# Gates placed around a scan, and logits placed ahead of a gather, in a fused decoder kernel

### Which function is being tuned?

```python
# state-space block: x is (16, 128, 128), inner width 256, 16 states
dt = softplus(dt_in @ W_dt + b_dt)
def step(h, inp):
    x_t, dt_t, B_t = inp
    h = h * exp(dt_t[:, :, None] * A) + dt_t[:, :, None] * B_t[:, None, :] * x_t[:, :, None]
    return h, h.sum(axis=2)
y = (scan(step) + x_conv * D) * silu(z)
return y @ W_out
# mixture: 64 experts x 32 slots = 2048 logits for each of 16 x 128 tokens
logits = (einsum('tzd,ed->tze', x, phi_w) + phi_b).reshape(t, z, 64, 32)
Dw = softmax(logits, axis=3)
C  = softmax(logits, axis=2)
X_tilde = einsum('tznp,tzd->npd', Dw, x)
...
Y = einsum('tznp,npH->tzH', C, Y_tilde)
```

### Which lines change?

The two gates of the finished group stood behind the next group's second scan. Now the first stands ahead of the next group's first scan, and the second right behind that scan. In the routing, TensorE now does the second half of a tile's logits directly behind the first half, and the gather after both.

```diff
             def group(g, par):
                 for q in range(4):
+                    if q == 0 and not (num(g) and g == 0):
+                        gate(g - 1, 0)
                     scan(g, q, 0, 0)
+                    if q == 0 and not (num(g) and g == 0):
+                        gate(g - 1, 1)
...
                     if not (num(g) and g == 0):
-                        if q == 0:
-                            gate(g - 1, 0)
-                            gate(g - 1, 1)
                         if q == 1:
                             block_stats(g - 1, 1 - par)
...
             for t in range(NT + 1):
                 if t + 1 < NT:
                     logits_A(t + 1)
+                    logits_B(t + 1)
                 if t > 0:
                     gather_slots(t - 1)
-                if t + 1 < NT:
-                    logits_B(t + 1)
```

### Where does the old version spend its time?

One profiled execution on the slowest core, in us unless ns is written; L12 is line 12 of the kernel. 1 busy time (PEld: TensorE's weight loads), 2 busy tenths in 40 slices (PEclk: granted clock), 3 DMA queues, 4 the chain that ended last, 5 costly groups with the idle time before them and its releaser, 6 DMA issues.

```text
span 993.3 us, 15932 instructions
## 1 busy us (share of the span) xinstructions
PE 832.1 (84%) x5330; PEld 495.5 (50%) x5330; DVE 759.7 (76%) x1127; ACT 531.3 (53%) x1050; POOL 571.8 (58%) x518
## 2 busy tenths in 40 slices
PE   6948898988799994788888957999759876888987
PEld 2313343433476752222232326999546664666765
DVE  3765989989898973789889965999446878489935
ACT  2656755755387872666667744112112233588862
POOL 0336978876244433589979986777224443144433
PEclk9978999999999997788879988999777985899999
DMA  4300000000000000000000014010100000000001
GB/s 115 85 1 0 1 0 0 1 1 0 16 21 17 18 1 1 0 1 0 1 0 0 0 43 129 1 53 1 33 1 0 0 4 6 6 11 7 6 2 43
DMA packets 23346, 15.55 MB, mean 16 GB/s; under 512 B 9225, under 2 KB 19694, under 8 KB 23166
## 3 DMA queue, kind: packets, MB, share of 16 engines
q1 hardware_dynamic: 22862, 14.35, 5.4%
q10 hardware_dynamic: 432, 0.53, 0.1%
HBM read 13.81 MB, written 1.05 MB: 15 GB/s over the span
## 4 chain that ended last, share of the span: by engine, by line
PE 33%; DVE 27%; issue 17%; POOL 16%; ACT 5%; DMA 1%; DVEq 1%; ACTq 0%; POOLq 0%; SPq 0%
POOL slots L509 4%; PE bank L1571 4%; POOL spare L522 4%; POOL arena L514 3%; DVE X L1033 3%; DVE arena L1103 3%; PE bank L1671 2%; DVE arena L1175 2%; PE bank L1718 2%; DVE spare L1103 2%; DVE slotsT L1103 2%; ACT arena L809 2%; POOL spare L526 2%; DVE lnst L1021 2%; PE bank L1644 2%
## 5 line engine op out<-in xcount | busy, mean ns | idle before, releaser
L439 POOL TENSOR_TENSOR arena<-slots,arena 128x2048 f32<-128x2048 f32 x16 | 72.1, 4524 | 36.6 <-ACT slots L759 23.6
L1740 PE MATMUL bank<-phiT,xT 128*128 128x512 f32 x128 | 79.7, 709 | 11.0 <-ACT xT L857 11.0
L707 ACT ACTIVATE bank<-arena 128x508 f32<-128x508 f32 (+1 forms) x128 | 83.2, 686 | 9.0 <-DVE slotsT L1103 3.7
L1175 DVE TENSOR_REDUCE arena<-bank 128x8 f32<-128x960 f32 x64 | 73.6, 1151 | 17.5 <-PE bank L1644 14.8
L514 POOL TENSOR_TENSOR arena<-slotsT,mxp 128x2048 f32<-128x2048 f32 x16 | 72.5, 4529 | 19.1 <-DVE mxp L1244 19.1
L1103 DVE TENSOR_TENSOR_SCAN arena<-bank,arena 128x1024 f32<-128x1024 f32 x32 | 71.8, 2276 | 14.4 <-ACT bank L707 12.0
L1766 PE MATMUL bank<-slots,X 128*128 128x512 f32 x128 | 72.7, 720 | 8.6 <-POOL slots L509 8.5
L809 ACT COPY arena<-bank 120x512 f32<-120x512 f32 x128 | 68.9, 593 | 18.2 <-PE bank L1671 18.0
L1177 DVE TENSOR_TENSOR arena<-bank,arena 128x960 f32<-128x960 f32 x64 | 74.1, 1158 | 2.2
L489 POOL TENSOR_TENSOR arena<-arena,hm 128x480 f32<-128x480 f32 x32 | 31.6, 987 | 70.0 <-ACT arena L828 70.0
L1671 PE MATMUL bank<-ident,arena 128*120 128x128 f32 x512 | 67.7, 276 | 1.3 <-ACT arena L809 1.3
(11 more groups left out here) (267 smaller groups left out, 2210.4 us busy)
## 6 DMA issues: line engine op xcount, KB each, us to landing
rC<-in_ctx SPq DMA_DIRECT2D x32, 60.0 KB, 1.8
arena<-in_x SPq DMA_DIRECT2D x4, 256.0 KB, 2.8
arena<-in_c_decay SPq DMA_DIRECT2D x1, 1024.0 KB, 4.9
rC<-in_mask_Bx1xSxS_ik SPq DMA_DIRECT2D x16, 60.0 KB, 1.9
out<-X SPq DMA_DIRECT2D x3, 256.0 KB, 2.3
arena<-in_L_attn_W_in ACTq DMA_DIRECT2D x1, 256.0 KB, 3.5
arena<-in_L_attn_conv_w ACTq DMA_DIRECT2D x1, 256.0 KB, 4.2
arena<-in_L_ffn_W_fc SPq DMA_DIRECT2D x1, 256.0 KB, 3.2
```

The costliest lines, as they stand in the source:

```text
L707: ins = A(bank[:, 2 * hf + i, :].rearrange("p (j n) -> p j n", j=GT)[:, :, 1:P], dt_all[:, c, ds(GW * g, GW)].rearrange("p (j n) -> p j n" ...
L1175: RED(m.rearrange("p b h n -> p b (h n)"), s, AX.X, ALU.max).then_inc(a_max, 1)
L1740: MM(bank[:, to, :], xT[:, t % 2, 0:P], phiT[:, 512 * i:512 * i + 512], start=True, stop=False)
```

### What were the times without the change?

| | |
|---|---|
| median of 3 runs | 987.09 us (982.26 to 998.0) |
| profiled execution, time | 995.16 us |
| profiled execution, span | 993.3 us |
| mean granted clock of TensorE | 0.905 of full |
| busy: TensorE | 832.1 us (84%) |
| busy: VectorE | 759.7 us (76%) |
| busy: ScalarE | 531.3 us (53%) |
| busy: GpSimd | 571.8 us (58%) |
| scans' busy time on VectorE, line 1103 into arena | 71.8 us in 32, idle before them 14.4 us |

### What did the forecast say?

VectorE was taken to pace the scans, GpSimd most routing tiles, and TensorE the tiles at a low clock. 987 - 11 (gates) + 1 (output projection), with 0 for the routing, gave 977 us, range 966 to 989.

### Did it help?

New time over old: 0.9847, so faster.

The kernel takes 972.06 us after the change (median of 4 runs, 969.41 to 974.83) beside 988.28 us before (4 runs, 982.26 to 998.0). The ratio is 0.9847, 95% interval 0.9809 to 0.9885: about 15 us faster.

The account below looks back on a forecast made before the run.

Parts of the forecast that it names:

- VectorE stops at each turn between two groups: Scans: late gates hold TensorE's sums, B's copies and the next decay; VectorE waits 3.87 then 0.34 us, 11.6 us over three turns.
- 11 us less 1 us: Scans: 3 x 3.6 = about 11 us gained, less 1 us for output projection work that meets the statistics sooner.
- 4.4 us was reckoned: Scans: with the gates moved, TensorE starts about 4.4 us earlier (two scans of 2.2 us), which covers the gap.
- the routing gains nothing: Routing: logits' second half about 5.7 us earlier, gather ending some 2.7 us later, about cancel: 0 us, give or take 4.
- the subtraction into the slots has to wait 2.7 us: Routing: the gather ends some 2.7 us later, and the first subtraction into the slots has to wait for that.
- The rival: Routing: the 1.18 us subtraction joins TensorE's loop, 15 tiles grow about 1.2 us each, 18 us lost, 995 us; no separate chance.

Follow-up runs that it names:

- the kernel with the earlier copy: Against the kernel before: gates as in the change, old routing order on TensorE, ScalarE copies the transposed tile ahead of its slot weights; 977.48 us, ratio 0.9881.

### Why was the prediction right or wrong?

The main cause of the measured gain is the gates: with them alone the kernel took 976.25 us beside 990.9 us for the kernel before in the same series (ratio 0.9879, interval 0.9818 to 0.9940, about 12 of some 15 us). The routing's new order alone gave 983.12 us (0.9942, 5.7 us); there the gain came from TensorE's clock.

The forecast was 977 us, 10 us less than before. The direction and the main mechanism were right. The forecast lies 5 us above the measured 972.06 us, which is about the routing's share, and that share it put at nothing.

- That VectorE stops at each turn between two groups because the gates hold back TensorE's next sums, those the copies of B, and those the next decay: right. In the traces VectorE waited 3.6 to 3.9 us at each of three turns before, and after it waits there no longer than 0.44 us. The change took the stretch from the second group to the last gate from 135.1 to 122.9 us in the two profiled runs; with the old gates and only the routing changed it took 133.6 us. The forecast was 11 us less 1 us for the output projection meeting the statistics sooner; 10.7 to 12.2 us came, so the subtracted 1 us was not needed. TensorE's products and sums start 2.9 and 3.7 us earlier where 4.4 us was reckoned, and that is still enough to cover the gap.
- That the routing gains nothing ("These about cancel: 0 us, give or take 4"): this step failed. It took the low clock of some tiles as given and weighed only which matmul comes ahead of which. The low clock belongs to the old order's stops. In the trace before, seven of the first 14 gathers took 4.6 to 5.8 us instead of 3.7 us. Behind six of these the second half of the next logits comes late, and so do ScalarE's copies of it (line 871), its slot weights (878) and, behind them, its copy of the transposed tile (857), for which TensorE stops 1.51 us:

```profile
504.19 0.59 ACT L871 COPY slotsT<-bank 128x512 f32<-128x512 f32 x1 [0.79 <-PE bank L1741]
...
504.67 2.23 ACT L878 ACTIVATE slots<-slots,rD 128x32 f32<-128x32 f32 x10
...
506.80 0.25 ACT L857 COPY xT<-bank 128x128 f32<-128x128 f32 x1
...
507.10 2.07 PE L1740 MATMUL bank<-phiT,xT 128*128 128x512 f32 x2 [1.51 <-ACT xT L857]
```

Behind four of these six stops the granted clock falls to 0.50, which is 1.2 GHz, and the next gather is slow again. From the full clock, 1.00, which is 2.4 GHz, it first falls behind stops of 1.52 and 1.53 us ahead of a transpose, which waits for the subtraction into the slots, and then behind pairs of shorter stops (0.75 and 0.70 us). What costs time is the clock and not the stop: GpSimd's seven waits of 0.5 to 2.5 us for the maxima (12.3 us in the routing, with a first one of 0.3 us) each come behind a slow gather, and behind the gathers of 3.7 us it does not wait. Behind two of the six stops of 1.51 us the clock stayed at 1.00; there the gather took 3.70 us, and GpSimd's next subtraction (line 514) came without a wait:

```profile
520.84 1.12 PE L1740 MATMUL bank<-phiT,xT 128*128 128x512 f32 x2 [1.51 <-ACT xT L857]
...
522.21 3.70 PE L1766 MATMUL bank<-slots,X 128*128 128x512 f32 x8
...
532.32 4.53 POOL L514 TENSOR_TENSOR arena<-slotsT,mxp 128x2048 f32<-128x2048 f32 x1
```

With the new order TensorE's stops come in two pieces, 1.32 and 0.64 us, the clock stays at 1.00, GpSimd's waits for the maxima come to 1.2 us, and its slot weights span 168.2 us in place of 179.2 us.

- The run that shows the clock to be the cause keeps the gates as in the change and the old order, and puts a matmul and a half of useless work into the stop: the clock stays at 1.00, the gathers take 3.70 us, the slot weights span 167.5 us, and the kernel takes 971.67 us beside 976.25 us for the same kernel without the extra work, as fast as with the whole change (972.06 us). At the full clock the old order thus loses nothing to the new one. The clock went between 1.00 and 0.50 within one tile of fp32 matmuls. The Trainium skill says in "TensorE: Matmul & The Clock Gate", section "A second HAM failure mode: psum-queue depth-cycling", that in a bf16 kernel short stops between groups of matmuls came often enough to make the clock go back and forth between its two levels; the traces agree.
- That the subtraction into the slots has to wait 2.7 us for the later gather: mis-sized. At the full clock it waits 0.6 us at most (3.2 us over 14 waits). The rival said that the subtraction joins TensorE's loop, that each tile then grows by 1.2 us, and that the kernel goes to 995 us. Its first half came: the transposes wait 1.32 us a tile for the subtraction. But GpSimd's own pace, 11.2 us a tile, hides that, and the tiles did not grow.

The sum that holds: 10.7 to 12.2 us from the gates and 5.7 us from the routing, against 15 us measured by the ratio. Not all that the routing gains reaches the end. With the extra work in the stop the routing took 199.6 us beside 207.8 us without it, 8.2 us less, and the median fell by 4.6 us; what lies behind the routing took 394.7 us in that trace beside 389.0 us. Over the six traces that part took 389.0 to 395.8 us, and the order of the routing does not sort them (old order 389.0, 393.9 and 395.8; new order 393.1 and 393.2); why it differs is open.

The whole kernel ran at a mean clock of 0.897 to 0.912 over 13 runs of the kernel before, against 0.919 to 0.929 in 4 runs after. Where the spread of times comes from is open too: the kernel before took 982 to 998 us, but the new order with the old gates took 981 to 989 us and the old order with the new gates 974 to 978 us. Whether the new order would also help at the low clock was not tried.

### What carries over to other kernels?

An operation that frees an accumulator belongs ahead of the next work on its engine, when the other engine's queue stands behind that accumulator: two gates of 0.66 us, put one and two scans earlier, took away a stop of 3.9 us. Before matmuls are reordered, look at the granted clock tile by tile and at what TensorE did before it fell; a tile that is fast in the same trace tells which engine sets the pace once the clock is full. A stop that is moved, and not removed or filled, can grow: in the kernel with the earlier copy it went from 1.51 to 2.48 us, in every second tile.

### What did the runs show of the hardware?

Within one tile the granted clock went from 1.00 to 0.50 behind a stop of 1.51 us and back to 1.00 some 3 to 7 us later. Not every such stop does it. In the routing of the kernel before, the clock fell behind four of six stops of 1.51 us, behind both of 1.52 and 1.53 us, and behind both pairs of some 0.75 and 0.70 us that began 2.3 us apart; it held behind two stops of 1.16 us. In the kernel with the earlier copy it fell behind all six stops of 2.48 us. After the change TensorE stands still for 1.96 us in a tile, in pieces of 1.32 and 0.64 us that begin 4.2 us apart, and the clock stayed at 1.00. So neither the longest stop nor their sum in a tile decides alone, and what does was not shown. Work without use can pay here: 1.3 us of useless matmuls in a tile made the kernel 4.6 us faster (976.25 to 971.67 us).
